# Contraction slices of adjacent features, another order of the first weight units, and edge permutation groups one step later in a graph-network and expert-FFN kernel

## The diff under test

Slice c of the contraction is now made of the 128 adjacent features 128c to 128c + 127, in the weights of the graph layer, in the first transposes, in the feature matmuls and in the aggregation. SP waits for the first tile of x before it asks for unit 0. The picks move from the DVE to the POOL, behind its constants, and the POOL asks for the bigger batch of indices behind them. On TensorE the transposes of the second tile move behind the feature matmuls. On ACT and the DVE the first units, the splits of the features and those of the transposed rows stand in another order. EARLY goes from 4 to 3, and every permutation group is multiplied one step later: groups 0 to 2 inside project(1, 1), groups 3 to 7 behind the head tiles, groups 8 to 14 behind slices 0 to 6 of project(2, 0). The diff, cut to its core:

```diff
-EARLY = 4
+EARLY = 3
...
-            v = w[half * D:(half + 1) * D, :].rearrange("(p c) n -> p c n", c=C)
+            v = w[half * D:(half + 1) * D, :].rearrange("(c p) n -> p c n", c=C)
...
+                if u == 0:
+                    sp.wait_ge(x_loaded[0], 16)
...
-            for a, ends in enumerate((src, dst)):
-                pool.dma_start(idx_b[:, a, P:HEAD * P], ends[P:HEAD * P].partition_broadcast(P))\
-                    .then_inc(batch_loaded, 16)
             made = [0]
...
+            pool.wait_ge(first_batch, 32)
+            for a in range(2):
+                for j, number in enumerate((row_no[:, 0:1], node[:, 1:2])):
+                    last = nc.gpsimd.tensor_scalar(head_pick[:, j * N + a * P:j * N + (a + 1) * P], idx_b[:, a, 0:P],
+                                                   number, None, ALU.is_equal)
+            last.then_inc(picker_ready, 1)
+            for a, ends in enumerate((src, dst)):
+                pool.dma_start(idx_b[:, a, P:HEAD * P], ends[P:HEAD * P].partition_broadcast(P))\
+                    .then_inc(batch_loaded, 16)
...
+            hi(0, 0, first=True)
+            feature_hi(0)
+            feature_hi(1)
             hi(1, 0, first=True)
+            hi(0, 1)
             for t in range(NT):
                 turn_hi(0, t)
             act.wait_ge(small_loaded, 16 * 6)
             nc.scalar.activation(bias_hi[:], bias[:], ACT.Copy).then_inc(bias_ready, 1)
-            hi(0, 1)
             hi(1, 1)
             hi(0, 2)
...
             hi(0, 4, parts=(1,))
+            table_hi(1, 1)
             destination_columns(3)
-            table_hi(1, 1)
+            late_destinations(3)
             destination_columns(4)
-            late_destinations(3)
+            late_destinations(4)
             destination_columns(5)
-            late_destinations(4)
+            late_destinations(5)
             destination_columns(6)
-            late_destinations(5)
             destination_columns(7)
             destination_columns(8)
-            hi(1, 4)
-            for n in range(9, 13):
-                destination_columns(n)
+            hi(1, 4, parts=(0,))
+            destination_columns(9)
+            hi(1, 4, parts=(1,))
+            destination_columns(10)
+            destination_columns(11)
             hi(0, 5, parts=(0,))
+            destination_columns(12)
+            hi(0, 5, parts=(1,))
             destination_columns(13)
-            hi(0, 5, parts=(1,))
             destination_columns(14)
...
             layer_norm(1, range(NT))
-            pick()
...
-            lo(0, 0)
...
+            lo(0, 0, parts=(0,))
+            feature_lo(0)
+            lo(0, 0, parts=(1,))
+            feature_lo(1)
             lo(1, 0)
-            for t in range(NT):
-                turn_lo(0, t)
...
-            lo(1, 1)
             dve.wait_ge(smallT, 1)
             nc.vector.tensor_copy(idx_col[:].rearrange("p a t -> p (a t)"), bank(6)[:, 0:2 * ET]).then_inc(small_ready, 1)
+            lo(1, 1, parts=(0,))
+            turn_lo(0, 0)
+            lo(1, 1, parts=(1,))
+            turn_lo(0, 1)
             lo(0, 2)
...
             chunk_rows(2)
+            table_lo(1, 1, (0,))
             chunk_rows(3)
-            table_lo(1, 1, (0,))
-            chunk_rows(4)
             table_lo(1, 1, (1,))
             decode_early()
-            chunk_rows(5)
             lo(0, 4, parts=(0,))
+            chunk_rows(4)
...
-                chunk_rows(i + 5)
+                chunk_rows(i + 4)
             lo(1, 4, parts=(0,))
+            chunk_rows(10)
+            lo(1, 4, parts=(1,))
             chunk_rows(11)
-            lo(1, 4, parts=(1,))
+            lo(0, 5, parts=(0,))
             chunk_rows(12)
-            lo(0, 5, parts=(0,))
+            lo(0, 5, parts=(1,))
             chunk_rows(13)
-            lo(0, 5, parts=(1,))
             chunk_rows(14)
...
                     last = transpose(turned_cn[k][t][:, c, :],
+                                     nf[:, t, c * P:(c + 1) * P] if k == 0 else
                                      nf[:, t, :].rearrange("p (q c) -> p c q", c=C)[:, c, :])
...
-            for t in range(NT):
-                turn(0, t)
+            turn(0, 0)
...
-                                                parts[part][:, t, :].rearrange("p (q c) -> p c q", c=C)[:, c, :],
+                                                parts[part][:, t, c * P:(c + 1) * P],
...
+            turn(0, 1)
...
-                if k == 1 and h == 1 and c == 1:
+                if k == 1 and h == 1 and c == 3:
                     pe.wait_ge(tablo_ready, 4)
                     permute(0)
-                if k == 1 and h == 1 and c == 3:
-                    permute(1)
...
                 if k == 1:
-                    permute(2)
+                    permute(1)
...
                         if k == 1:
-                            permute(3)
+                            permute(2)
...
-                    last = nc.tensor.matmul(high_cn[:, c, :], nf[:, t, :].rearrange("p (q c) -> p c q", c=C)[:, c, :],
+                    last = nc.tensor.matmul(high_cn[:, c, :], nf[:, t, c * P:(c + 1) * P],
                                             pT[:, t, :], start=t == 0, stop=t == NT - 1)
```

More of the change, by code:

```diff
@@ L611, in _, with feature_hi @@
                 nc.scalar.activation(nf_hi[:, t, :], nf[:, t, :], ACT.Copy).then_inc(nfhi_ready, 1)
-            hi(0, 0, first=True)
-            for h in range(2):
+            def feature_hi(h):
                 act.wait_ge(feat_done, h + 1)
@@ L879, in turn_lo @@
                                         ALU.subtract).then_inc(turned_lo, 1)
-            def pick():
-                dve.wait_ge(consts, 6)
-                dve.wait_ge(first_batch, 32)
-                for a in range(2):
-                    for j, number in enumerate((row_no[:, 0:1], node[:, 1:2])):
-                        last = nc.vector.tensor_scalar(head_pick[:, j * N + a * P:j * N + (a + 1) * P], idx_b[:, a, 0:P],
-                                                       number, None, ALU.is_equal)
-                last.then_inc(picker_ready, 1)
             layer_norm(1, range(NT))
-            pick()
             for t in range(NT):
@@ L896, in _, with feature_lo @@
                     .then_inc(nflo_ready, 1)
-            lo(0, 0)
-            for h in range(2):
+            def feature_lo(h):
                 dve.wait_ge(feathi_ready, h + 1)
```

## What the kernel has to compute

```python
feat = concatenate([n_f[edge_src], n_f[edge_dst]], axis=1)   # 8192 x 2048
e_hh = relu(feat[:128] @ W_hh + b_hh)
e_oo = relu(feat[128:768] @ W_oo + b_oo)
e_ho = relu(feat[768:] @ W_ho + b_ho)
logit = (concatenate([e_hh, e_oo, e_ho]) @ W_a + b_a)[:, 0]
alpha = softmax of logit over the edges of each edge_dst
z_f = segment_sum(alpha[:, None] * n_f[edge_src], edge_dst)
h_new = relu(concatenate([n_f, z_f], axis=1) @ W_hn + b_hn)  # and W_on for nodes from 64
```

## Where the time went without the edit

| | us |
|---|---|
| median of 3 runs | 741.45 (741.44 to 741.81) |
| profiled execution, its own time | 739.22 |
| its span in the trace | 737.5 |
| TensorE busy with matmuls | 699.4 |
| DVE busy | 503.0 |
| ACT busy | 383.7 |
| POOL busy | 226.7 |

### One profiled run, no edit

One profiled execution on the slowest core, in us unless ns is written; L12 is line 12 of the kernel. 1 busy time (PEld: TensorE's weight loads), 2 busy tenths in 40 slices (PEclk: granted clock), 3 DMA queues, 4 the chain that ended last, 5 costly groups with the idle time before them and its releaser, 6 DMA issues.

```text
span 737.5 us, 9610 instructions
## 1 busy us (share of the span) xinstructions
PE 699.4 (95%) x3313; PEld 550.0 (75%) x3313; DVE 503.0 (68%) x697; ACT 383.7 (52%) x502; POOL 226.7 (31%) x334
## 2 busy tenths in 40 slices
PE   3999998998989899999998999999999999999998
PEld 3877776786655556587877888888888888888886
DVE  5898689399999999758887435645346554456453
ACT  3753989676755554738454433543324534345440
POOL 3292668799876885600500000000000000000000
PEclk9999999999999999999999999999999999999999
DMA  8785321422000005508555366444664535654411
GB/s 315 278 337 185 159 103 69 172 114 115 2 1 1 0 2 192 219 1 310 172 202 204 140 227 216 135 184 148 227 227 156 180 145 202 227 188 153 178 50 58
DMA packets 50059, 114.22 MB, mean 155 GB/s; under 512 B 2245, under 2 KB 35397, under 8 KB 44906
## 3 DMA queue, kind: packets, MB, share of 16 engines
q1 hardware_dynamic: 49418, 112.95, 41.9%
q0 software_dynamic: 160, 0.66, 0.2%
q10 hardware_dynamic: 448, 0.20, 0.1%
HBM read 112.74 MB, written 1.05 MB: 154 GB/s over the span
## 4 chain that ended last, share of the span: by engine, by line
PE 62%; POOL 14%; DVE 9%; ACT 7%; issue 5%; DMA 1%; DVEq 0%; SPq 0%; ACTq 0%; POOLq 0%
PE ps L1354 18%; PE ps L1356 17%; PE ps L1355 17%; POOL peak L547 5%; POOL pen L552 4%; POOL oh_src L549 4%; PE ps L1324 3%; DVE wlo L841 2%; ACT oh_dst L754 2%; PE ps L1590 2%; ACT chunk_col L663 2%; ACT whi L605 2%; ACT chunk_gap L658 1%; POOL wlo L558 1%; PE ps L1345 1%
## 5 line engine op out<-in xcount | busy, mean ns | idle before, releaser
L841 DVE TENSOR_TENSOR wlo<-raw,whi 128x2048 fp32r<-128x2048 f32 x99 | 224.4, 2290 | 63.3 <-ACT whi L605 62.5
L605 ACT ACTIVATE whi<-raw 128x2048 fp32r<-128x2048 f32 x104 | 196.0, 1912 | 85.8 <-PE ps L1356 64.7
L1354 PE MATMUL ps<-whi,nT 128*128 128x512 f32 x392 | 157.0, 400 | 0.2 <-ACT act_g L797 0.2
L1356 PE MATMUL ps<-wlo,nT 128*128 128x512 f32 x392 | 152.9, 390 | 0.0
L1355 PE MATMUL ps<-whi,nT 128*128 128x512 f32 x392 | 152.9, 390 | 0.0
L1033 DVE SCALAR_TENSOR_TENSOR ps<-ps,xt 128x1024 f32<-128x1024 f32 x80 | 97.3, 1227 | 2.3 <-PE ps L1380 1.3
L1354 PE MATMUL ps<-whi,gT_hi 128*128 128x512 f32 x240 | 93.5, 390 | 1.8 <-issue 1.8
L1356 PE MATMUL ps<-wlo,gT_hi 128*128 128x512 f32 x240 | 93.5, 389 | 0.0
L1355 PE MATMUL ps<-whi,gT_lo 128*128 128x512 f32 x240 | 93.4, 389 | 0.0
L1288 DVE TENSOR_TENSOR gw<-act_g,route 128x512 f32<-128x512 f32 x32 | 20.7, 689 | 105.1 <-ACT act_g L805 105.1
L1354 PEld LDWEIGHTS ps<-whi,nT 128*128 128x128 f32 x392 | 73.6, 188 | 18.5 <-issue 3.6
(11 more groups left out here) (270 smaller groups left out, 940.8 us busy)
## 6 DMA issues: line engine op xcount, KB each, us to landing
raw<-n_L_ffn_values_down_dram SPq DMA_DIRECT2D x16, 2048.0 KB, 8.1
raw<-in_L_ffn_values_up_dram SPq DMA_DIRECT2D x16, 2048.0 KB, 7.4
raw<-in_L_gnn_W_hh_dram SPq DMA_DIRECT2D x8, 1024.0 KB, 8.8
raw<-in_L_gnn_W_oo_dram SPq DMA_DIRECT2D x8, 1024.0 KB, 6.0
raw<-in_L_gnn_W_ho_dram SPq DMA_DIRECT2D x8, 1024.0 KB, 4.7
raw<-in_L_gnn_W_hn_dram SPq DMA_DIRECT2D x8, 1024.0 KB, 4.7
raw<-in_L_gnn_W_on_dram SPq DMA_DIRECT2D x8, 1024.0 KB, 4.8
xt<-in_x_dram SPq DMA_DIRECT2D x4, 512.0 KB, 7.3
```

Source lines behind the costliest of these rows:

```text
L605: nc.scalar.activation(half(whi, s, j, down), half(raw, s, j, down), ACT.Copy)\
L841: nc.vector.tensor_tensor(half(wlo, s, j, down), half(raw, s, j, down), half(whi, s, j, down).bitcast(F32), ALU.subtract)\
L1354: nc.tensor.matmul(o, a_hi, b_hi, start=start, stop=False)
L1356: return nc.tensor.matmul(o, a_hi, b_lo, start=False, stop=stop)
```

## Forecast, written ahead of the run

TensorE was taken as the bound, with the DVE close behind in the first 140 us. Terms 2.9 + 0.8 - 0.1 + 0.7 - 0.4 + 0.4 = 4.3 us gave 734.9 profiled, 737.1 median; range 733.4 to 740.3.

## Timing with the edit

Run time went down by 0.6%.

The changed kernel took 737.36 us (median of six runs, 735.59 to 737.8) against 741.45 for the kernel of before: a ratio of 0.994, 95% interval 0.9926 to 0.9953, 4.1 us faster where 4.3 were forecast. Two later sets of runs, on other chips, gave 0.9984 (0.997 to 0.9998; twelve runs, median 739.68) and 0.9945 (0.9926 to 0.9964; eight runs, 737.05). So the gain was 4.1, 1.2 and 4.7 us: the direction is firm, the size is not, and the experiments are largely about why.

What follows compares the result with a forecast made beforehand.

Steps and rivals of the forecast that it cites:

- Start, +2.9: First projection: features start at 14.9 and take 4.8 us, first weight matmul at 20.6 instead of 23.45; 2.9 us gained.
- Hole, +0.8: Second set of units: TensorE's 0.78 us wait for the DVE's residual of unit 2 goes; 0.8 us gained.
- New waits, -0.1: Bucket test and counts behind the moved subtractions: two waits of about half a microsecond against small holes; 0.1 us lost.
- Group 0, +0.7: Edge permutation: TensorE's wait of 0.73 us at group 0 goes; 0.7 us gained.
- the tail, -0.4: Last permutation groups, second projection: waits of about 0.9, 1.45 and 1.45 us at groups 10, 12, 13; 0.4 us lost.
- Last group: End of the edge permutation: the last group comes only 2 to 2.5 us earlier than 141.53, at no cost.
- Aggregation, +0.4: Aggregation's 32 matmuls: adjacent loads save 0.8 us, of which half counts; 0.4 us gained (0 to 0.8).
- Picks starved: Rival at the start: picks on the POOL are held up beside DVE subtractions; gain about 2, 739.4 us; chance 0.12.
- Loads that bring nothing: Rival for features and aggregation: adjacent columns load no faster, features keep 8.1 us; gain 1.1, 740.3 us; chance 0.08.
- The weights' rate: Rival for weight loads: 4 KB pieces at 214 GB/s, 4.9 us a megabyte; 4 us slower, 745; chance 0.06.
- It doesn't reach the end: Rival: x no earlier, features take 6.0 us, ACT's columns take 1.5 in the tail; gain 1.25, 740.2; chance 0.08.
- A sign of being wrong that came: At the weight loads: the prediction would be wrong if ACT waits longer for the W_hh loads; no size given.

Runs made afterwards that it cites:

- the third chip: The changed kernel itself run again on a third chip, against the kernel of before there: 737.05 us, ratio 0.9945.
- The second chip: The changed kernel itself run again on a second chip, against the kernel of before there: 739.68 us, ratio 0.9984.
- the first trace: Profiled execution of the changed kernel in its first set of runs, against the profiled one of before (739.22 us): 737.6 us.
- the zeros filled in first: Changed kernel with bias operands filled from 5 to 64 rows, the fills at the head of the POOL's order, against the kernel of before: 735.83 us, ratio 0.9926.
- the strided kernel: Changed kernel with feature and aggregation matmuls reading every eighth column again, against the kernel of before: 739.06 us, ratio 0.9981.
- the 8 KB kernel: Changed kernel with the layer's weights loaded in pieces of 8 KB instead of 4, against the changed kernel beside it: 736.93 us against 737.05.
- eights of 64 rows: Changed kernel with bias operands zero-filled to 64 rows: fills late 739.18 us, fills first 735.83, the latter with the old permutation 736.46.
- the pairs: Changed kernel with the eight bias matmuls spread as pairs behind the first four slices, against the kernel of before: 738.61 us, ratio 0.997.

## Looking back

### Why the prediction was right, point by point

The trace of the third chip has no fall between 60 us and the first dot, like the one of before, so the sum can be checked against it without that disturbance. Its rows, and then two of the kernel of before that the earlier trace rows lack:

```profile
21.34 0.48 PE L1368 MATMUL ps<-whi,tab_dst 128*128 128x512 f32 x1
...
32.73 0.50 PE L1368 MATMUL ps<-whi,tab_dst 128*128 128x512 f32 x1
...
171.40 1.23 DVE L1046 SCALAR_TENSOR_TENSOR ps<-ps,xt 128x1024 f32<-128x1024 f32 x1 [1.20 <-PE ps L1394]
...
322.45 0.50 PE L1602 MATMUL ps<-whi,nT 128*128 128x512 f32 x1 [0.38 <-DVE zT L1238]
...
340.96 0.50 PE L1602 MATMUL ps<-whi,zT 128*128 128x512 f32 x1 [0.57 <-DVE wlo L858]
...
347.91 0.50 PE L1602 MATMUL ps<-whi,zT 128*128 128x512 f32 x1 [0.31 <-DVE wlo L858]
```

```profile
175.31 1.23 DVE L1033 SCALAR_TENSOR_TENSOR ps<-ps,xt 128x1024 f32<-128x1024 f32 x1 [1.32 <-PE ps L1380]
...
326.72 0.50 PE L1590 MATMUL ps<-whi,nT 128*128 128x512 f32 x1
```

Lead of TensorE: 23.45 - 21.34 = 2.1 us at the first weight matmul, 35.72 - 32.73 = 3.0 at the second set, 175.31 - 171.40 = 3.9 at the first dot, 326.72 - 322.45 = 4.3 behind the aggregation. The forecast was 4.3, on the profiled execution 734.9. At the end 3.3 are left (739.22 - 735.92): one microsecond went behind the aggregation, 0.88 of it in the two waits for W_on. The first trace of before has none there, but its second one waits 0.38 us, so they are not the change's alone.

That the sum meets the forecast is in part luck: in this trace the start brought 0.8 us less than forecast and the permutation 0.6 more. The second chip's gain of 1.2 us is not explained by the sum. Its one trace of the changed kernel would come to about 734.8 without its fall and its three waits for weights (738.73 - 1.6 - 2.3, an estimate from these rows); whether such waits hold down the other executions there stays open.

- **Start, +2.9.** 2.96, 2.77 and 2.11 in three traces of the changed kernel. The bulk of the features was forecast from 14.9 and ran from 14.94, 15.09 and 15.55; of 4.8 us for them 4.92, 4.96 and 5.16 were measured (30 of 32). In the first trace ten steps were of 0.21 us and eighteen of 0.12, close to the thirteen and the 0.109 put forward. The prediction gave no cause for the slow pace; it is the lower level of the clock, and 13 features came before its rise in the first trace, 14 to 28 in the other traces of the same adjacent features. So the hit of the first trace is luck, within a spread of over 1 us that the forecast lacked. The second tile of x was put 0.75 earlier; it came 1.0 earlier in the first trace and 0.6 to 0.8 on average. Of the start's parts only the stride and SP's wait were tested by themselves, not the moved picks and transposes.
- **Hole, +0.8.** The wait at the second set is gone in every trace: the lead grows by 0.9 us between the first and the second set.
- **New waits, -0.1.** One of 0.21 at the ranks in the first trace, none in the third; none at the bucket counts in the first trace.
- **Group 0, +0.7, and the tail, -0.4.** The wait of group 0 went. Groups 10, 12 and 13 waited 0.61, 1.20 and 0.95 us where 0.9, 1.45 and 1.45 were forecast, and the last two for the DVE's rows, not for ACT. All other waits of the permutation together rose by 0.1. Here the term was mis-sized: +0.3 forecast, 0.87 measured. 0.63 of that is the wait of group 0 less this 0.1; about 0.2 wasn't traced.
- **Last group.** "2 to 2.5 us earlier" was wrong: 141.51 and 140.43 against 141.53. It moved behind a slice more, which takes back 2.7 of the lead of 3.8 (on the third chip project(2, 1) begins at 143.5 instead of 147.3). So the sign "the POOL's first window about 2 us earlier" did not come: 142.89 and 141.81 against 142.92. As the prediction said, the windows didn't mind: the first dot came 3.9 us earlier, and the loop from the first to the last dot takes 102.9 us in both kernels, with or without falls in it.
- **Aggregation, +0.4.** 0.35.
- **Rivals.** *Picks starved*: they took 2.35 us in the first trace and made nobody wait in any; no two-input subtraction of the DVE ran beside them. With the zeros filled in first, two of them took 1.06 us each beside the DVE's normalization, and still nobody waited. The prediction's "others 0.6 to 0.82" took a minimum and a median of the earlier trace rows for a range: the other seven took 0.6 to 2.36 us. (Two subtractions of the DVE with two inputs ran beside the windows from 149.46 in the first trace, and there a POOL operation of 0.45 us took 4.36, as the Trainium skill's SBUF — State Buffer, section Who interferes with whom, would have it; it cost nothing visible.) *Loads that bring nothing*: refuted by the strided kernel. Its price leaves out its own late start (23.9 against 23.45): with it the gain would have been 0.7 and the time 740.8, not 740.3. *The weights' rate*: not by the size of the pieces, as the 8 KB kernel shows, but the price existed in some executions, 0.79 + 0.32 + 1.21 us in one trace. *It doesn't reach the end*: the second chip's 1.2 us is near this rival's 1.25, but not by its steps, as its trace has x 0.8 us earlier and the features in 4.96 us.
- **A sign of being wrong that came.** ACT does wait longer for the loads of W_hh: 1.6, 3.1 and 1.7 us in the three traces of the changed kernel, 0.8 and 1.1 in those of before. TensorE felt it in one of the three only, 0.79 + 0.32 us.

Not foreseen at all were the falls of the clock on TensorE's path. They strike both kernels, so the medians compare; the two profiled executions of the first set, one with and one without them, don't.

### What to carry to other kernels

Read the granted clock by stretches before comparing two traces stage by stage; a fall of 3.4 us on a busy TensorE costs 1.6 us, more than most single terms of this change gave. Where the record of the clock has not begun, go by the pace of the matmuls. Take contraction slices as adjacent columns where the layout of the weights can be chosen to match: at the higher clock the load of 128 strided fp32 columns took 338 ns instead of 192. After an earlier start, ask which load was just in time before.

### What was not expected of the hardware

- The first matmuls of the program ran at the pace of the lower clock, 0.21 us a step, until a rise at 15.26 to 21.92 us that came at another matmul in each execution; the views print a granted clock of 1.00 there, as nothing is recorded before the rise.
- Strided features ran in steps of 0.24 us at either level of the clock, their loads at 338 ns; adjacent ones ran in steps of 0.21 us at the lower level (loads at 330 ns) and 0.12 at the higher (192 ns). So with the stride these matmuls gained nothing from the higher clock.
- Eight bias matmuls of 5 rows in a row were followed, in some executions, by a fall of the granted clock to 0.50. In the ten traces with such eights five of the twenty were, 2.2 to 3.2 us after their start, and no trace has another fall between 60 and 160 us. None of the six eights of 64 rows was followed by one, nor any of the pairs; that the number of rows is the cause is not shown.
- Other falls came at about 283 us in most traces and at about 218 and 243 in six each, and cost next to nothing: the loop from the first to the last dot (102.8 to 103.3 us) and the 40.75 us from there to the aggregation were as long with them as without.
- Going over from the weights' matmuls of 128 rows to the bias matmuls and back took TensorE 0.3 us beyond the matmuls, with 5 rows as with 64.
